# Batch norms of a graph convolution: statistics per chunk, scale and shift as one ScalarE step in pieces, next products per chunk

## The diff under test

The first norm behind each convolution ("bn1a", "bn1c"): its statistics are taken in `stats_dve`, chunk by chunk inside `conv_dve`, one chunk behind the copy. `coef_dve` makes a scale `bnsc` and a shift `bnsh` = beta - mean * scale, two steps more than before. `pieces_act` has ScalarE apply scale, shift and maximum in one step, in two pieces for each half (1500 and 1625 columns). `stats_again_dve` takes the next norm's statistics piece by piece behind it.

"bn1b": ScalarE (`chunks_act`) does the first half and VectorE (`chunks_dve`) the second, both by chunk, and `conv_pe` waits by chunk before it multiplies the chunk's tiles. "bn1d": VectorE multiplies by the scale and adds the residual in one step by chunk, ScalarE adds the shift and takes the maximum, and the transposes wait by chunk.

```diff
     def conv_pe(e, g, src, wa, wb, bias, ready=None, steps=None):
         e.wait_ge(*of(*(("c1", "loads") if ready else (g, "weights"))))
-        if ready:
-            e.wait_ge(*of(*ready))
-        lin_n_pe(e, g, src, 2, wa, D, range(T), bias=bias[0:1, :], sem="conv_p")
+        for ci, (n0, w) in enumerate(CH):
+            if ready:
+                for k in range(2):
+                    e.wait_ge(*of(ready, "done", k, ci))
+            lin_n_pe(e, g, src, 2, wa, D, range(n0 // P, (n0 + w) // P), bias=bias[0:1, :], sem="conv_p")
...
             e.tensor_copy(c1ag[ci % 2][:, 0, 0:w], banks.of(g, "turned", ci, 0)[:, 0:w]).then_inc(
                 *put("conv_v", g, "turned", ci, 0))
+            if ci:
+                stats_dve(e, g, ci - 1)
+        stats_dve(e, g, len(CH) - 1)
...
+    PIECES = [(0, 3), (3, len(CH))]
+
+    def stats_dve(e, g, ci):
+        n0, w = CH[ci]
         for k in range(2):
-            for c in range(T):
-                ins = e.bn_stats(bns[:, k * T + c, :], v[:, k, c * P:(c + 1) * P])
-        settle(e, ins, "conv_v")
+            e.wait_ge(*of(g, "second", ci, k))
+            e.bn_stats(bns[:, k * len(CH) + ci, :], c1h2[:, k, n0:n0 + w]).then_inc(*put("conv_v"))
+
+    def stats_again_dve(e, g):
         for k in range(2):
+            for j, (c0, c1) in enumerate(PIECES):
+                e.wait_ge(*of(g, "done", k, j))
+                for ci in range(c0, c1):
+                    n0, w = CH[ci]
+                    e.bn_stats(bns[:, k * len(CH) + ci, :], c1h2[:, k, n0:n0 + w]).then_inc(*put("conv_v"))
+
+    def coef_dve(e, g, gg, bb):
+        e.wait_ge(*last("conv_v"))
...
         settle(e, e.tensor_tensor(bnsc, bnsc, gg, ALU.mult), "conv_v")
-        for k in range(2):
-            e.tensor_scalar(v[:, k, :], v[:, k, :], bnm[:, k, 0:1], bnsc[:, k:k + 1], ALU.subtract, ALU.mult).then_inc(
-                *put("conv_v", g, "scaled", k))
-
-    def bn_act(e, g, bb, relu):
+        settle(e, e.tensor_tensor(bnsh, bnm[:, :, 0], bnsc, ALU.mult), "conv_v")
+        settle(e, e.tensor_tensor(bnsh, bb, bnsh, ALU.subtract), "conv_v", g, "coef")
...
+    def pieces_act(e, g):
+        coef_act(e, g)
         for k in range(2):
-            e.wait_ge(*of(g, "scaled", k))
-            e.activation(c1h2[:, k, :], c1h2[:, k, :], ACT.Relu if relu else ACT.Identity, bias=bb[:, k:k + 1]).then_inc(
-                *put("conv_s", g, "done", k))
+            for j, (c0, c1) in enumerate(PIECES):
+                v = c1h2[:, k, CH[c0][0]:sum(CH[c1 - 1])]
+                e.activation(v, v, ACT.Relu, bias=bnsh[:, k:k + 1], scale=bnsc[:, k:k + 1]).then_inc(
+                    *put("conv_s", g, "done", k, j))
...
+        for ci in range(len(CH) + 1):
+            if ci < len(CH):
+                e.tensor_scalar(part(ci), part(ci), bnsc[:, 1:2], bnsh[:, 1:2], ALU.mult, ALU.add).then_inc(
+                    *put("conv_v", g, "scaled", ci))
+            if ci:
+                e.wait_ge(*of(g, "scaled", ci - 1))
+                e.tensor_scalar(part(ci - 1), part(ci - 1), 0.0, None, ALU.max).then_inc(
+                    *put("conv_v", g, "done", 1, ci - 1))
...
-        bn_dve(e, "bn1a", c1p["c1_g"], [("c1a", "second", len(CH) - 1, 1)])
-        bn_dve(e, "bn1b", c1p["bn1_g"], [("bn1a", "done", 1)])
+        coef_dve(e, "bn1a", c1p["c1_g"], c1p["c1_b"])
+        stats_again_dve(e, "bn1a")
+        coef_dve(e, "bn1b", c1p["bn1_g"], c1p["bn1_b"])
+        chunks_dve(e, "bn1b")
         conv_dve(e, "c1b", c1bias[1])
...
-        settle(e, e.tensor_tensor(c1h2, c1h2, XT, ALU.add), "conv_v")
-        e.tensor_scalar(c1h2, c1h2, 0.0, None, ALU.max).then_inc(*put("conv_v", "c1", "resid"))
+        for ci, (n0, w) in enumerate(CH):
+            for k in range(2):
+                v = c1h2[:, k, n0:n0 + w]
+                e.scalar_tensor_tensor(out=v, in0=v, scalar=bnsc[:, k:k + 1], in1=XT[:, k, n0:n0 + w], op0=ALU.mult,
+                                       op1=ALU.add).then_inc(*put("conv_v", "c1", "plus", k, ci))
         for t in range(T):
             add_x_dve(e, "c1", t, "conv_v")
...
+        coef_act(e, "bn1d")
+        for ci, (n0, w) in enumerate(CH):
+            for k in range(2):
+                v = c1h2[:, k, n0:n0 + w]
+                e.wait_ge(*of("c1", "plus", k, ci))
+                e.activation(v, v, ACT.Relu, bias=bnsh[:, k:k + 1]).then_inc(*put("conv_s", "c1", "resid", k, ci))
```

More of the change, by code:

```diff
@@ L2536, in program @@
     C1B = C1 + 2580
-    bns, bnm = at(C1B, 2 * T, 6, p=128), at(C1B + 300, 2, 2, p=128)
-    bnsc, bntm = at(C1B + 304, 2, p=128), at(C1B + 308, 2, p=128)
+    bns, bnm = at(C1B, 2 * len(CH), 6, p=128), at(C1B + 300, 2, 2, p=128)
+    bnsc, bnsh, bntm = (at(C1B + 304 + 2 * i, 2, p=128) for i in range(3))
     c1ag = [at(C1B + 312 + i * 1000, 2, 500, p=128) for i in range(2)]
@@ L2630, in conv_act @@
                              bias=bb[:, oo:oo + 1]).then_inc(*put("conv_s", g, "second", ci, oo))
[L2632 to L2635, removed]
+    PIECES = [(0, 3), (3, len(CH))]
+    def stats_dve(e, g, ci):
+        n0, w = CH[ci]
         for k in range(2):
-            for c in range(T):
-                ins = e.bn_stats(bns[:, k * T + c, :], v[:, k, c * P:(c + 1) * P])
-        settle(e, ins, "conv_v")
+            e.wait_ge(*of(g, "second", ci, k))
+            e.bn_stats(bns[:, k * len(CH) + ci, :], c1h2[:, k, n0:n0 + w]).then_inc(*put("conv_v"))
+    def stats_again_dve(e, g):
         for k in range(2):
-            ins = e.bn_aggr(bnm[:, k, :], bns[:, k * T:(k + 1) * T, :].rearrange("p a b -> p (a b)"))
+            for j, (c0, c1) in enumerate(PIECES):
[6 more added lines that the diff above has]
+        for k in range(2):
+            ins = e.bn_aggr(bnm[:, k, :], bns[:, k * len(CH):(k + 1) * len(CH), :].rearrange("p a b -> p (a b)"))
         settle(e, ins, "conv_v")
@@ L2646, in bn_dve, with coef_act @@
         settle(e, e.tensor_tensor(bnsc, bnsc, gg, ALU.mult), "conv_v")
-        for k in range(2):
-            e.tensor_scalar(v[:, k, :], v[:, k, :], bnm[:, k, 0:1], bnsc[:, k:k + 1], ALU.subtract, ALU.mult).then_inc(
-                *put("conv_v", g, "scaled", k))
-    def bn_act(e, g, bb, relu):
+        settle(e, e.tensor_tensor(bnsh, bnm[:, :, 0], bnsc, ALU.mult), "conv_v")
+        settle(e, e.tensor_tensor(bnsh, bb, bnsh, ALU.subtract), "conv_v", g, "coef")
+    def coef_act(e, g):
         e.wait_ge(*of(g, "var"))
@@ L2653, in bn_act @@
         e.activation(bnsc, bntm, ACT.Sqrt).then_inc(*put("conv_s", g, "std"))
+        e.wait_ge(*of(g, "coef"))
+    def pieces_act(e, g):
+        coef_act(e, g)
         for k in range(2):
-            e.wait_ge(*of(g, "scaled", k))
-            e.activation(c1h2[:, k, :], c1h2[:, k, :], ACT.Relu if relu else ACT.Identity, bias=bb[:, k:k + 1]).then_inc(
-                *put("conv_s", g, "done", k))
+            for j, (c0, c1) in enumerate(PIECES):
+                v = c1h2[:, k, CH[c0][0]:sum(CH[c1 - 1])]
+                e.activation(v, v, ACT.Relu, bias=bnsh[:, k:k + 1], scale=bnsc[:, k:k + 1]).then_inc(
+                    *put("conv_s", g, "done", k, j))
@@ new lines, in chunks_act, with chunks_dve, part @@
+    def chunks_act(e, g):
+        coef_act(e, g)
+        for ci, (n0, w) in enumerate(CH):
+            v = c1h2[:, 0, n0:n0 + w]
+            e.activation(v, v, ACT.Relu, bias=bnsh[:, 0:1], scale=bnsc[:, 0:1]).then_inc(
+                *put("conv_s", g, "done", 0, ci))
+    def chunks_dve(e, g):
+        def part(ci):
+            n0, w = CH[ci]
+            return c1h2[:, 1, n0:n0 + w]
+        for ci in range(len(CH) + 1):
[6 more added lines that the diff above has]
+                    *put("conv_v", g, "done", 1, ci - 1))
@@ L2659, in l1_gnn_pe @@
     def l1_gnn_pe(e):
         conv_pe(e, "c1a", XT, c1w[0], c1w[1], c1bias[0], steps=[l1_mix_pe(e)])
-        conv_pe(e, "c1b", c1h2, c1w[2], c1w[3], c1bias[1], ("bn1b", "done", 1))
+        conv_pe(e, "c1b", c1h2, c1w[2], c1w[3], c1bias[1], "bn1b")
         banks.clear()
[L2663 to L2671, removed]
+        for ci, (n0, w) in enumerate(CH):
+            for t in range(n0 // P, (n0 + w) // P):
+                ps, before = banks.take("c1", "out", t)
+                if before:
+                    e.wait_ge(*of(*before))
+                for kk in range(2):
+                    if t == n0 // P:
+                        e.wait_ge(*of("c1", "resid", kk, ci))
+                    ins = e.transpose(ps[0:P, kk * 128:(kk + 1) * 128], c1h2[:, kk, t * P:(t + 1) * P], ident[:, :])
+                ins.then_inc(*put("conv_p", "c1", "mm", t))
@@ L2675, in l1_gnn_dve @@
         conv_dve(e, "c1a", c1bias[0], [l1_mix_dve(e)])
-        bn_dve(e, "bn1a", c1p["c1_g"], [("c1a", "second", len(CH) - 1, 1)])
-        bn_dve(e, "bn1b", c1p["bn1_g"], [("bn1a", "done", 1)])
+        coef_dve(e, "bn1a", c1p["c1_g"], c1p["c1_b"])
+        stats_again_dve(e, "bn1a")
+        coef_dve(e, "bn1b", c1p["bn1_g"], c1p["bn1_b"])
+        chunks_dve(e, "bn1b")
```

(26 more changed lines are left out.)

## The program it belongs to

```
def _bn(x, gamma, beta):
    m = jnp.mean(x, axis=0)
    v = jnp.mean((x - m) ** 2, axis=0)
    return gamma * (x - m) * jax.lax.rsqrt(v + EPS) + beta

def _hconv(x, src, dst, ew, w1, b1, w2, b2, g, b):
    h = jax.nn.relu(x @ w1 + b1)
    msg = ew[:, None] * h[src]
    agg = jax.ops.segment_sum(msg, dst, num_segments=x.shape[0])
    h = agg @ w2 + b2
    return jax.nn.relu(_bn(h, g, b))

residual = x
h = _hconv(x, src, dst, hyperedge_weight, c1_w1, c1_b1, c1_w2, c1_b2, c1_g, c1_b)
h = jax.nn.relu(_bn(h, bn1_g, bn1_b))
h = _hconv(h, src, dst, hyperedge_weight, c2_w1, c2_b1, c2_w2, c2_b2, c2_g, c2_b)
h = _bn(h, bn2_g, bn2_b)
return jax.nn.relu(h + residual)
```

## The kernel as it stood

| | us |
|---|---|
| median of 3 runs (lowest, highest) | 8009.29 (8005.3, 8013.14) |
| the profiled execution | 8006.92 |
| its span in the profile | 8005.1 |
| busy: PE 5638.0, PEld 3418.6, DVE 4350.8, ACT 996.9, POOL 4152.6 | |
| from the first convolution's product to the first matmul of the second | 39.43 |
| from the second convolution's product to the first transpose | 49.56 |

### Profiler output for the unedited kernel

How to read it: one execution, slowest core, us unless ns; L and a number is a source line. 1 busy time by engine, 2 the same in 40 slices (tenths; PEclk the granted TensorE clock), 3 DMA queues, 4 the chain that set the end, 5 groups by cost and what they waited for, 6 DMA issues and landing times. The chain is left out here.

```text
span 8005.1 us, 71785 instructions
## 1 busy us (share of the span) xinstructions
PE 5638.0 (70%) x20790; PEld 3418.6 (43%) x20790; DVE 4350.8 (54%) x10812; ACT 996.9 (12%) x2592; POOL 4152.6 (52%) x4069
## 2 busy tenths in 40 slices
PE   4764757737677768847695777386778888884886
PEld 3443433325544333336543444254443224333775
DVE  7565367773255545552245877685643884546111
ACT  1211011111100010011100222120010001001221
POOL 1776737714357647705363666007753774772232
PEclk9996568859888866569855999598889998665998
DMA  1110423325533323316432333203333773333454
GB/s 50 42 42 18 99 85 103 103 51 165 136 102 105 92 69 105 105 42 174 121 80 49 94 94 93 48 15 105 102 86 116 210 210 100 105 105 83 160 162 123
DMA packets 355848, 791.04 MB, mean 99 GB/s; under 512 B 96685, under 2 KB 212667, under 8 KB 341299
## 3 DMA queue, kind: packets, MB, share of 16 engines
q0 software_dynamic: 213504, 491.66, 24.4%
q1 hardware_dynamic: 141963, 294.80, 10.8%
HBM read 708.94 MB, written 77.24 MB: 98 GB/s over the span
## 5 line engine op out<-in xcount | busy, mean ns | idle before, releaser
L2052 PE MATMUL bank<-arena 128*125 128x256 f32 (+3 forms) x5824 | 2551.2, 538 | 919.0 <-DMA arena<-TAB,arena 420.0
L2035 POOL DMA_INDIRECT arena<-TAB,arena x2080 | 1982.2, 953 | 1403.3 <-DMA TAB<-arena 767.0
L2052 PEld LDWEIGHTS bank<-arena 128*125 128x125 f32 x5824 | 1105.1, 229 | 2315.2 <-DVE arena L2075 721.1
L2095 DVE TENSOR_TENSOR arena<-bank,arena 125x256 f32 (+3 forms) x2912 | 1359.8, 467 | 1265.3 <-PE bank L2052 989.4
L2035 POOL DMA_INDIRECT arena<-TABa,arena x832 | 838.7, 1008 | 568.1 <-DVEq L138 250.8
L2075 DVE TENSOR_SCALAR arena<-arena 128x125 f32<-128x125 f32 x2080 | 667.5, 321 | 70.7 <-DMA TAB<-arena 35.1
L1263 POOL DMA_INDIRECT SUM<-arena x192 | 307.8, 1603 | 621.4 <-DVE arena L1484 586.3
L1672 POOL DMA_INDIRECT REC<-arena x400 | 471.0, 1178 | 290.1 <-DVE arena L1890 168.5
L1314 PE MATMUL bank<-arena 128*128 128x256 f32 x2048 | 484.2, 393 | 132.0 <-DVE arena L1472 69.7
L1481 DVE TENSOR_TENSOR arena<-bank,arena 128x512 f32<-128x512 f32 x96 | 66.5, 692 | 923.6 <-PE bank L1328 923.6
L297 PE MATMUL bank<-arena 128*125 128x256 f32 (+4 forms) x1600 | 445.7, 426 | 121.1 <-issue 47.0
(11 more groups left out here) (493 smaller groups left out, 5727.6 us busy)
## 6 DMA issues: line engine op xcount, KB each, us to landing
arena<-L_ffn_pack SPq DMA_DIRECT2D x32, 2054.0 KB, 8.2
arena<-L_ffn_pack SPq DMA_DIRECT2D x64, 1026.0 KB, 5.5
arena<-TAB,arena POOLq DMA_INDIRECT x2080, 2.8
arena<-DLR SPq DMA_DIRECT2D x52, 500.0 KB
arena<-SLR SPq DMA_DIRECT2D x31, 500.0 KB
arena<-TABa,arena POOLq DMA_INDIRECT x832, 2.8
TAB<-arena SPq DMA_DIRECT2D x20, 625.0 KB
arena<-L_ffn_b SPq DMA_DIRECT2D x96, 128.0 KB, 5.5
```

The costliest lines, as they stand in the source:

```text
L2035: e.indirect_dma_start(out=m.G[k % RING][:, 0:m.width], out_offset=None, in_=m.table[:, :], in_offset=bass.IndirectOffsetOnAxis(ap=eidx[:, ...
L2052: e.matmul(ps[0:P, 0:m.full], m.S[k % SRING], m.G[k % RING], start=True, stop=True).then_inc(*put("pass_p", m.g, "summed", k))
L2095: e.tensor_tensor(o, banks.of(m.g, "added", k)[0:P, 0:m.full], o, ALU.add).then_inc(*put("pass_v", m.g, "added", k))
```

## On the chip

The edit saved 0.77% of the run time.

The changed kernel took 7946.85 us (median of 4 runs, 7942.83 to 7952.31) against 8008.78 us (median of 4, 8005.30 to 8013.14). The ratio of the runs is 0.9923, with a 95% interval of 0.9907 to 0.9939: 61.9 us, or 0.8%, faster, clear of zero. The forecast was 7956 with a range of 7940 to 7975. The profiled execution took 7947.97 us.

A forecast was written before the change was run, and what follows sets the result against it. Two serial VectorE/ScalarE chains in layer 1, with TensorE and DMA idle, were taken as the bound. Gains of 24.5 and 28.4 us sum to 52.9, giving 7956 us by the median, range 7940 to 7975 for 8 in 10.

The forecast's parts named there:

- the first stretch: Layer 1, from ScalarE's last step writing the product to the next matmul: 39.5 us to become 15.0, 24.5 gained.
- the second: Layer 1, from the end of the second product to the next layer norm: 59.3 us to become 30.95, 28.4 gained.
- Both stretches are chains with nothing beside them: In both stretches each link waits for the one before, so a microsecond saved there is saved in the whole.
- The twelve statistics are hidden in the loop: Chunk loop: a 1.2 us pair fits VectorE's 4.20 us idle time; rival: not hidden, up to 7.5 us a loop, chance 0.06.
- bn_stats of 500 columns on the line through 125 and 256: Norm statistics: 1.076 ns a column plus 57 ns fixed, so 0.595 us for 500 columns and 7.5 us for 14.
- The rival that needed 2.4 us for one: Slower than before: 500-column bn_stats far from linear, gain eaten from about 2.4 us; about 8040 at 3 us; chance 0.02.
- The overlap of VectorE's steps: Statistics and sums start before the previous one ends; the skill's rule against it would add 2.3 and 1.1 us, forecast 7959.
- The variance's step costs 0.17: First norm's coefficients: the variance's small step was counted without a wait for GpSimd's fill.
- The sentence on the shared port pair: Skill's rule on two-port VectorE operations: variance's step would wait 0.4 us for GpSimd's fill, 7956.8 instead of 7956.4.
- Three VectorE steps and a hand-over of 0.1 to TensorE, 1.45: End of first stretch: scale 0, scale 1, maximum 0 take 1.35 us, hand-over 0.1, then the matmul at 15.0 us.
- 25 additions in 9.0: End of second stretch: the 25 additions to X follow the 14 sums in VectorE's queue and take 9.02 us as before.
- The likeliest one's own range: The main forecast of 7956 us, chance 0.80, with its own range of 7945 to 7968.

The follow-up runs named there:

- the fill experiment: Changed kernel with GpSimd's accumulator fill for the second convolution waiting for the second norm's root: first stretch 19.49 us instead of 15.40; one run, 7954.46 us.
- the repeated comparison: Changed kernel run again without edit, against the kernel before on the same chip: median 7952.16 us of 5 against 8007.95 of 15, ratio 0.9929.

## Review

### Why the prediction was right

The mechanism held step by step, and the sum was 52.9 us where the stretches gave 53.3. That the two are this close is partly luck: the first stretch gave 0.4 us less than forecast and the second 0.9 more.

- *Both stretches are chains with nothing beside them.* Held: 24.06 of 24.5 and 29.3 of 28.4 us, and what comes before and after kept its length within what it moves by itself. TensorE did not stop behind its first chunk either: its first groups of the next product start at 2824.42, 2827.77 and 2828.39 without idle time between, and the next pass did 42 and 43 matmuls in two stretches of 26.5 us (from 2893.00 and from 3026.00).
- *The twelve statistics are hidden in the loop.* Held: the loop's pace didn't change. The price named for the case that they weren't, up to 7.5 us a loop, was a loose bound: left behind the loop they cost 3.3, because VectorE's share of the loop ends 3.5 us before the product does.
- *bn_stats of 500 columns on the line through 125 and 256.* Held: 14 in 7.45 us for 7.5; one takes 0.667. The rival that needed 2.4 us for one is gone.
- *The overlap of VectorE's steps, against the Trainium skill's rule in the prediction.* Held: the 14 sums of 734 and 606 ns took 8.41 us, where without overlap they would take 9.5. The section that the prediction sets against this, in the Trainium skill, "VectorE: DVE Perf Modes", "The DRAIN you can't avoid", goes on "A next op that is not held starts earlier", which the prediction left out; the 8.41 goes with that sentence.
- *The variance's step costs 0.17.* Wrong by 0.37: it met the fill. The sentence on the shared port pair, which had this at 0.4, was right, and the fill experiment showed it on a larger scale.
- *Three VectorE steps and a hand-over of 0.1 to TensorE, 1.45.* It was 1.57: the steps took 1.31, and from the last one's end to the matmul it is 0.26. With the 0.37 of the fill this is why the first stretch ended at 15.40 and not at 15.0; the other terms together were 0.1 too dear.
- *25 additions in 9.0.* 8.26. The rows of before were TensorE's pace, not VectorE's: in the first 2.20 us from its first transpose on it stood at the lower clock level (0.50) and did ten transposes, five tiles in 0.44 us each, while VectorE needs 0.33. Now eight tiles lie ready when VectorE comes.

```profile
3512.80:3515.00 2.20, 2.20 (x10) 2.20 (x11) 1.37 (x4) 0.00 (x0) 0.00 (x0) 0.50 0.03 7
3515.00:3518.00 3.00, 3.00 (x23) 3.00 (x22) 3.00 (x9) 0.00 (x0) 0.00 (x0) 0.77 0.00 0
```

Three runs take a part of the change back and price it: 6.2 us for the statistics inside the loops, 8.1 for the longer columns, 3.8 for the products by chunk. If these add, some 35 of the 53.3 us have no run of their own (ScalarE's one step for scale, shift and maximum beside VectorE's statistics, and VectorE's whole-tile scaling, sum and maximum made one pass); they rest on the rows of both kernels, which show the old steps gone and the new ones in their place.

The measured median lies 9 us under the forecast and inside its range, but not by a step of it: the repeated comparison gave 7952.16. The likeliest one's own range (7945 to 7968) holds both.

### What to carry to other kernels

Where the table of stretches shows TensorE at nothing, no transfer in flight and two engines by turns, add the chain up instruction by instruction; here that came within 2% and 3% of the gain of the two stretches although five kinds of step had never run at that size. Statistics that need only a chunk belong into the loop that makes the chunk, but count first what the engine has free behind its last share of the loop, since that is hidden already. And before a total is set against a sum of steps, run the unchanged kernel a second time with a profile: here a part that nothing had touched moved by 8 us.

### What was not expected of the hardware

A fill by GpSimd held a VectorE step of two columns for 0.37 us and a 500-column scaling for 4.5, each to within 0.3 us of the fill's end, while two-input VectorE steps, bn_stats and ScalarE ran on under it. TensorE's first matmul came 0.26 us after VectorE's last chunk step (a `TENSOR_SCALAR`) in the changed kernel (0.25 to 0.26 in its variants), where it had come 0.10 after ScalarE's step and 0.05 after VectorE's whole-tile maximum before (it ran from 3509.33 to 3512.75, the matmul came at 3512.80); why is open. And TensorE's clock after a stretch in which it stood still is not the same in every execution: over the first 12 us of the next product it was granted 0.50 in one profile of the kernel before and 0.87 in the other, and in the first of these the next gather came 4.8 us later behind the matmul.
